# Feed-forward stages: the queries' norms move from the queries to the scale of the exponentials

**Trace summary.** The page is one execution under the profiler, slowest core; times in us unless marked ns, Lnnn a source line. Parts: engine busy times, 40 slices in busy tenths (PEclk is TensorE's granted clock), DMA queues, the critical chain, the costliest instruction groups (busy, mean ns, idle before and its releaser), DMA issues. The chain is left out here.

```text
span 2136.5 us, 45550 instructions
## 1 busy us (share of the span) xinstructions
PE 1979.9 (93%) x16998; PEld 1089.5 (51%) x16998; DVE 1791.1 (84%) x2383; ACT 1366.1 (64%) x3435; POOL 1235.1 (58%) x599
## 2 busy tenths in 40 slices
PE   6586899999999999799999999968999999999997
PEld 2233555655555555345544444334555555555553
DVE  6986799999999997468888888447999999999993
ACT  8455566667666666336676767745666667666663
POOL 0216878887777776434122222257778877877760
PEclk9799999999999999999999999979999999999999
DMA  2003211211111111142321222022111211211111
GB/s 65 0 1 103 59 38 36 46 41 33 44 41 36 36 43 24 61 133 66 92 52 51 52 52 52 15 83 72 43 36 36 48 39 36 46 37 35 41 31 45
DMA packets 85473, 101.38 MB, mean 47 GB/s; under 512 B 13504, under 2 KB 60552, under 8 KB 83208
## 3 DMA queue, kind: packets, MB, share of 16 engines
q1 hardware_dynamic: 82824, 96.77, 18.0%
q10 hardware_dynamic: 2432, 1.70, 0.3%
HBM read 33.94 MB, written 10.49 MB: 21 GB/s over the span
## 5 line engine op out<-in xcount | busy, mean ns | idle before, releaser
L853 POOL TENSOR_TENSOR ffn_RN<-ffn_SS,ffn_mhalf 128x16 f32<-128x16 f32 x128 | 372.5, 2910 | 266.5 <-DVE ffn_SS L799 266.0
L847 POOL TENSOR_TENSOR ffn_QK<-ffn_T 128x1024 f32<-128x1024 f32 x128 | 421.5, 3293 | 18.9 <-DVE ffn_T L747 18.7
L594 ACT ACTIVATE ffn_PB<-ffn_s,ffn_NM 128x128 f32<-128x128 f32 x1024 | 360.2, 385 | 102.9 <-DVE ffn_NM L769 102.5
L2001 DVE TENSOR_REDUCE attn_b_NX<-attn_b_s 128x1 f32<-128x512 f32 (+3 forms) x608 | 364.4, 656 | 60.0 <-PE attn_b_s L1702 57.7
L1919 ACT ACTIVATE attn_b_PT<-attn_b_s 128x1024 f32<-128x1024 f32 (+1 forms) x320 | 284.0, 939 | 122.3 <-PE attn_b_s L1736 121.9
L638 ACT ACTIVATE ffn_SQ<-ffn_w 128x1024 f32<-128x1024 f32 x128 | 131.1, 1024 | 305.3 <-DVE ffn_T L747 305.0
L841 POOL TENSOR_TENSOR ffn_PB<-ffn_PB,ffn_RDEN 128x1024 f32<-128x1024 f32 x128 | 243.6, 1903 | 26.9 <-DVE ffn_RDEN L732 26.9
L379 PE MATMUL ffn_w<-ffn_Wqkv,ffn_H 128*128 128x512 f32 x512 | 245.4, 602 | 10.1 <-ACT ffn_SQ L638 5.6
L763 DVE TENSOR_TENSOR ffn_QK<-ffn_QK,ffn_RN 128x1024 f32<-128x1024 f32 x128 | 246.7, 1928 | 1.4 <-POOL ffn_RN L853 0.3
L594 ACT ACTIVATION_READ_ACCUMULATOR ffn_PB<-ffn_s,ffn_NM 128x1 f32 x1024 | 230.6, 225 | 0.0
L1702 PE MATMUL attn_b_s<-attn_b_KS,attn_b_QS 62*128 62x512 f32 (+3 forms) x768 | 222.4, 402 | 0.7 <-DVE attn_b_NX L2001 0.5
(11 more groups left out here) (250 smaller groups left out, 3771.5 us busy)
## 6 DMA issues: line engine op xcount, KB each, us to landing
ffn_Voff<-ffn_Vcur SPq DMA_DIRECT2D x248, 128.0 KB, 2.3
ffn_H<-ffn_Y SPq DMA_DIRECT2D x64, 128.0 KB, 2.5
ffn_H<-ffn_U SPq DMA_DIRECT2D x64, 128.0 KB, 2.5
attn_b_QS<-attn_b_qk_parts SPq DMA_DIRECT2D x64, 128.0 KB
attn_b_KS<-attn_b_qk_parts SPq DMA_DIRECT2D x64, 128.0 KB
attn_b_qk_parts<-attn_b_RP SPq DMA_DIRECT2D x6, 1024.0 KB, 8.3
ffn_rope<-in_ffn_rope_dram SPq DMA_DIRECT2D x4, 1024.0 KB, 7.9
attn_b_rope<-attn_b_OS SPq DMA_DIRECT2D x252, 16.0 KB
```

What stands on the lines that cost most here:

```text
L594: last = act.activation(PB[:, x % 2, e, p, :], s_ps[:, e, p * P:(p + 1) * P], ACT.Exp, bias=NM[:, x % 2, e, p:p + 1], accum_out=DEN[:, x % ...
L847: pool.tensor_tensor(QK[:, x % 2, :, :, :].rearrange("p c q k -> p (c q k)"), T1[:, :, :, :].rearrange("p c h k -> p (c h k)"), T2[:, :, : ...
L853: pool.tensor_tensor(RN[:, x % 2, :], SS[:, x % 2, :], mhalf[:, :], ALU.pow).then_inc(rnorm, 1)
L2001: dve.tensor_reduce(at, bank, AX_X, ALU.max, negate=True).then_inc(s1_read, 1)
```

**Starting point.**

- median of 3 runs: 2142.66 us (2141.34 to 2147.51)
- span of the profiled execution: 2136.5 us
- TensorE (PE) busy: 1979.9 us, 93%
- VectorE (DVE) busy: 1791.1 us, 84%
- ScalarE (ACT) busy: 1366.1 us, 64%
- GpSimd (POOL) busy: 1235.1 us, 58%

**Reference program.**

```python
def _layer(x, wqkv, qs, ksc, wo, lg, lb, w1, b1, w2, b2):
    b, n, _ = x.shape
    h = shift_token(x)
    qkv = h @ wqkv
    q, k, v = jnp.split(qkv, 3, axis=-1)
    ...
    q = l2norm(q) * qs
    k = l2norm(k) * ksc
    q, k = rotary_xpos(q, k)
    o = local_attention(q, k, v)     # softmax(mask(8 q k^T)) v, per window
    ...
    x = x + o @ wo
    h = shift_token(x)
    mu = h.mean(-1, keepdims=True)
    var = h.var(-1, keepdims=True)
    h = (h - mu) / jnp.sqrt(var + 1e-05) * lg + lb
    h = h @ w1 + b1
    a, g = jnp.split(h, 2, axis=-1)
    h = a * jax.nn.gelu(g, approximate=False)
    x = x + h @ w2 + b2
    return x
```

**Modification.** The queries are no longer multiplied by their norm; the keys still are. The inverse norms of the queries are kept in a ring of four slots. The negated maxima of the raw scores are multiplied by them, and the exponentials take them as their scale, one column per head.

```diff
--- before.py
+++ after.py
@@ -31,6 +31,7 @@
 NSTEP = NB * NQ
 LAG = 3
 PR = 4
+NRING = 4
 
 
 CT = 2
@@ -172,7 +173,7 @@
         H1 = sb("H1", [P, 2, NB, P])
         SQ = sb("SQ", [P, 2, NH, DH])
         SS = sb("SS", [P, 2, 2 * NH])
-        RN = sb("RN", [P, 2, 2 * NH])
+        RN = sb("RN", [P, NRING, 2, NH])
         mhalf = sb("mhalf", [P, 2 * NH])
         T1 = sb("T1", [P, 2, NH, DH])
         T2 = sb("T2", [P, 2, NH, DH])
@@ -203,8 +204,8 @@
         qk_mm, squared, roped, sumsq, clamped, rope_sum, rnorm, scaled = (
             sem(n) for n in ("qk_mm", "squared", "roped", "sumsq", "clamped", "rope_sum", "rnorm", "scaled"))
         turned, qt, kt, v_mm, v_read = (sem(n) for n in ("turned", "qt", "kt", "v_mm", "v_read"))
-        scores, negmax, probs, rden, normed = (
-            sem(n) for n in ("scores", "negmax", "probs", "rden", "normed"))
+        scores, rawmax, negmax, probs, rden, normed = (
+            sem(n) for n in ("scores", "rawmax", "negmax", "probs", "rden", "normed"))
         p_turned, pt, o, ot = (sem(n) for n in ("p_turned", "pt", "o", "ot"))
         gate_mm, value_mm, wo_mm, centre_mm, mean_mm, w2_mm = (
             sem(n) for n in ("gate_mm", "value_mm", "wo_mm", "centre_mm", "mean_mm", "w2_mm"))
@@ -593,6 +594,7 @@
                 for p in range(NPAIR):
                     last = act.activation(PB[:, x % 2, e, p, :], s_ps[:, e, p * P:(p + 1) * P], ACT.Exp,
                                           bias=NM[:, x % 2, e, p:p + 1],
+                                          scale=RN[:, x % NRING, 0, 2 * p + e:2 * p + e + 1],
                                           accum_out=DEN[:, x % 2, e, p:p + 1])
                 last.then_inc(probs, 1)
 
@@ -759,15 +761,18 @@
                     x = i + 1
                     dve.wait_ge(rope_sum, x + 1)
                     dve.wait_ge(rnorm, x + 1)
-                    qk = QK[:, x % 2, :, :, :].rearrange("p c q (e k) -> p (c q e) k", k=DH)
-                    dve.tensor_tensor(qk, qk, RN[:, x % 2, :].unsqueeze(2).broadcast_to([P, 2 * NH, DH]), ALU.mult)\
+                    key = QK[:, x % 2, 1, :, :].rearrange("p q (e k) -> p (q e) k", k=DH)
+                    dve.tensor_tensor(key, key, RN[:, x % NRING, 1, :].unsqueeze(2).broadcast_to([P, NH, DH]), ALU.mult)\
                        .then_inc(scaled, 1)
                 if real(i):
                     dve.wait_ge(scores, i + 1)
                     if i >= 2:
                         dve.wait_ge(probs, 2 * i - 2)
                     dve.tensor_reduce(NM[:, i % 2, :, :], s_ps[:, :, :].rearrange("p e (q k) -> p e q k", k=P),
-                                      AX_X, ALU.max, negate=True).then_inc(negmax, 1)
+                                      AX_X, ALU.max, negate=True).then_inc(rawmax, 1)
+                    dve.wait_ge(rawmax, i + 1)
+                    dve.tensor_tensor(NM[:, i % 2, :, :], NM[:, i % 2, :, :],
+                                      RN[:, i % NRING, 0, :].rearrange("p (q e) -> p e q", e=2), ALU.mult).then_inc(negmax, 1)
                 g = mlp_at(i, "w2")
                 if g is not None:
                     l, t = g // NT, g % NT
@@ -848,9 +853,10 @@
                                        T1[:, :, :, :].rearrange("p c h k -> p (c h k)"),
                                        T2[:, :, :, :].rearrange("p c h k -> p (c h k)"), ALU.add).then_inc(rope_sum, 1)
                     pool.wait_ge(clamped, x + 1)
-                    if x >= 2:
-                        pool.wait_ge(scaled, x - 1)
-                    pool.tensor_tensor(RN[:, x % 2, :], SS[:, x % 2, :], mhalf[:, :], ALU.pow).then_inc(rnorm, 1)
+                    if x >= NRING:
+                        pool.wait_ge(probs, 2 * (x - NRING + 1))
+                    pool.tensor_tensor(RN[:, x % NRING, :, :].rearrange("p c h -> p (c h)"), SS[:, x % 2, :], mhalf[:, :],
+                                       ALU.pow).then_inc(rnorm, 1)
                 if i == 2:
                     pool.wait_ge(s_rope1, 16)
                     scale_rope(1, slice(0, NT))
```

**After the run.** Change in run time: +3.3%.

The changed kernel takes 2216.76 us (median of 5 runs, 2208.53 to 2219.14) against 2145.36 us for the one before (5 runs, 2141.34 to 2149.16): a ratio of 1.0332, with a 95% interval of 1.0313 to 1.0351. It is 71 us slower. The profiled execution took 2219.14 us, with a span of 2217.4 us.

A forecast was written before the change was run, and what follows sets the result against it. The prediction took TensorE as the closer limit and VectorE, with its waits for TensorE, as the second. Of TensorE's bubbles, 0.23 us times 128 tiles would go, 30 us, giving 2113 us, range 2082 to 2143 us.

The forecast's parts named there:

- The scale as a column should cost ScalarE nothing.: ScalarE's exponentials: a column as scale adds no time, since they already read a bias column; ScalarE busy 288.55 of 430 us.
- The product on 128x8 should take what the reciprocal on 128x8 takes, 192 ns.: VectorE's added multiplication of the maxima by the queries' inverse norms: 192 ns; net VectorE loses some 0.77 us per tile.
- I take 0.96 us off: VectorE's multiplication by the norms, 1024 columns halved: 0.96 us less per tile, from 1923 ns in the mean.
- Most of that is not gained, since TensorE's own work does not shrink.: Of about 98 us saved on VectorE over 128 tiles, most does not shorten the kernel; 30 us does.
- TensorE's bubbles behind VectorE: TensorE's idle time waiting for VectorE: 0.4 us per tile, visible and hidden, of which 0.23 us goes, 30 us in all.
- The way to a slower kernel: Longer exponentials, or the added product on TensorE's loop: 0.2 us per tile, 26 us more, 2168 us; chance of slower 0.09.

**Why the prediction was wrong.**

The forecast was 30 us faster, 2113 us in a range of 2082 to 2143; the kernel became 71 us slower, 2216.76 us. The main cause is two added costs that the forecast priced at 0 and at 0.19 us per tile: an exponential that takes a column as scale, and a small product that waits for GpSimd. With both left out the kernel took 2132.7 us; with the column alone 2179.2 us (46.5 more), with the product alone 2172.9 us (40.2 more), with both 2216.8 us (the kernel before took 2143.3 us beside the first three and 2145.4 us beside the last).

- "The scale as a column should cost ScalarE nothing." This step failed. The argument was that the exponentials already read a column as bias, and that ScalarE was busy for only 289 of 430 us. Each exponential begins 0.44 us after the one before it instead of 0.34 us (by the starts in one tile: 1811.40 to 1813.81 before, 1877.45 to 1880.51 after, seven steps each), so eight of them take 0.74 us more per tile. The kernel before with nothing changed but a column of ones as scale took 2181.9 us, 38.6 us more. The slack was real as a sum but not where it was needed: the copy of the turned queries, the GELUs and the sums all stand behind the exponentials in time, and TensorE waits for what follows from them. TensorE's projection of the values waited 51.9 us for the copy in the changed kernel. The trace before has no such wait, nor has the one with both costs left out; with the column alone it was 22.3 us, with the product alone 13.6 us. With the column alone and that copy moved between the halves of the exponentials the wait was gone, but the kernel still took 2171.0 us: TensorE then waited 27.5 us for the GELUs, and VectorE 35.1 us for the sums. So the column's cost is shown; how it is shared among what follows the exponentials stays open. The Trainium skill, "ScalarE: Activation LUTs", section "What ACT_TABLE_LOAD costs", states that each [128,1] pointer operand of an ACTIVATE adds about 93 ns. The traces agree: from start to start it is 93 ns, between the shortest cases 91 ns (445 against 354), and in the mean duration 77 ns (462 against 385).

- "The product on 128x8 should take what the reciprocal on 128x8 takes, 192 ns." This step failed too. It took 762 ns in the mean, from 166 to 1084, and ended with GpSimd's addition of the two halves of the rotation, 0.03 us behind it in the timeline of one tile. The reciprocal reads one tensor of SBUF, the product two. An instruction of the same size and place that reads one (a maximum over one element) took 161 ns, and with it the kernel needed 2136.4 us where the product made it 2172.9 us, both without the column. The nearest row by size was not the nearest by kind: the row to use was the multiplication by the norms, whose 1923 ns in the mean, and up to 2.71 us beside GpSimd, were already a sign that such an instruction waits. The Trainium skill, "SBUF — State Buffer", section "Who interferes with whom", says that a VectorE instruction with two SBUF inputs contends with a GpSimd instruction that reads SBUF, that the later one is blocked until the first ends, and that a `tensor_reduce` on trn2 never contends. The traces agree with each of the three: the product waited for the addition (762 ns in the mean against a shortest of 166), it ended 0.03 us behind it, and the maximum over one element took 161 ns inside it.

- "I take 0.96 us off" VectorE per tile. Half the columns was taken as half the time. Of the 1928 ns some 0.7 us was waiting for GpSimd, which does not halve: the shortest case took 1212 ns. With the halving alone the multiplication took 1394 ns, 0.53 us less. By the shortest cases in the traces 512 columns take 641 ns. In the changed kernel VectorE's sum was 0.67 us less and 0.76 us more per tile, so it gained nothing at all.

- "Most of that is not gained, since TensorE's own work does not shrink." The mechanism held. With neither added cost the kernel was 10.6 us faster than before, ratio 0.9957 (0.9942 to 0.9972). TensorE stayed busy for 1135.7 us of two stretches of 1150 us together (250 to 850 and 1500 to 2050 us) and 1135.1 us before, while VectorE's busy time fell from 1072 to 1021 us in them. The term was mis-sized: TensorE's bubbles behind VectorE gave 0.08 us per tile, not 0.23 us. The forecast put the bubbles at 0.4 us per tile, visible and hidden; the visible ones, 3.99 of 430 us, are 0.1 us of a tile, and no row or run shows the hidden 0.3 us. (The tile of 10.2 us is 10.3 us by its own row, 29 in 300 us, which does not touch the sum.)

- The way to a slower kernel was named, with both causes in it and 26 us as its price, and given 9%. What was missing was a price for the column, which was put at nothing on the grounds of slack, the right row for the product, and the view that in a loop where TensorE idles for 4 us of 430 any engine that gets later can stop it.

**What to carry to other kernels.**

Price a VectorE instruction that reads two SBUF tensors by what GpSimd is doing beside it, not by its size: eight columns cost 0.76 us here, and the same place cost 0.16 us with one input. Moving a factor into the scale of an activation is not free when the activations are many and short: here it was paid 1024 times, 93 us of ScalarE's time in all. That few wide activations would pay less is likely, but no run here tried them. And when TensorE is full, relief of the second engine is worth little (10.6 us for 68 us of VectorE), while lateness of another engine can come through: 39 to 47 of the 93 us for ScalarE.

**What the runs showed of the hardware.**

The mutual waiting of VectorE and GpSimd is counted as busy time in the profile. GpSimd's addition of 128x1024 took 3293 ns in the mean before and 2773 ns after, when VectorE's multiplication by the norms became half as wide. The two instructions in the kernel before (shortest, median and longest duration in ns):

```profile
L763 DVE TENSOR_TENSOR ffn_QK<-ffn_QK,ffn_RN x128: 1212/1713/2843, 186.4 to 2075.8; 128x1024 f32<-128x1024 f32 x128
```

```profile
L847 POOL TENSOR_TENSOR ffn_QK<-ffn_T x128: 2343/3335/3442, 180.9 to 2068.0; 128x1024 f32<-128x1024 f32 x128
```

At one tile of that kernel the chain can be read: GpSimd's division of the probabilities (L841), VectorE's multiplication by the norms (L763), GpSimd's addition (L847).

```profile
1817.13 1.89 POOL L841 TENSOR_TENSOR ffn_PB<-ffn_PB,ffn_RDEN 128x1024 f32<-128x1024 f32 x1
...
1818.40 1.71 DVE L763 TENSOR_TENSOR ffn_QK<-ffn_QK,ffn_RN 128x1024 f32<-128x1024 f32 x1
...
1818.99 3.33 POOL L847 TENSOR_TENSOR ffn_QK<-ffn_T 128x1024 f32<-128x1024 f32 x1
```

VectorE starts at 1818.40 but ends at 1820.11, 1.09 us after GpSimd's division ends at 1819.02. GpSimd's next starts at 1818.99 and ends at 1822.32, 2.21 us after VectorE's end. Both figures are 0.12 or 0.13 us under the shortest cases, 1.21 and 2.34 us. So each seems to do all but its first tenth of a microsecond when the other is done, and the durations that the profile gives are 0.5 and 1.0 us longer than the shortest cases. A spread between the shortest and the mean duration of one form is the sign to look for.
